# Where a Mamba-2 mixer's two scaled copies of its input are made: one engine for each, or one copy from the other

## The chip, the cores and the metric

One core of one Trainium2 chip runs the whole program. The metric is the device time of one execution in microseconds. The engines are named as the profile names them: PE is TensorE (matmuls), PEld its weight loads, DVE is VectorE, ACT is ScalarE, POOL is GpSimd, SP is SyncE, which here only issues DMAs. Each engine works through its own list of instructions in order; semaphores tie the lists together.

## The reference

A token tensor x of 2 x 512 tokens by 512 features goes through a layer norm, a Mamba-2 block and a dense layer with LoRA experts, both with residuals. The change touches the Mamba-2 block alone, of which this is the core (128 heads of 64 channels, state of 128, 8 groups of B and C, chunks of 128 tokens):

```python
xch = (hs * dt[..., None])                                    # b, chunk, token, head, channel
A_cum = cumsum(dt * A)                                        # within a chunk
Y_diag = einsum("bzlhn,bzshn,bhzls,bzshp->bzlhp", Cc, Bc, L, xch)
decay_states = exp(A_cum[..., -1:] - A_cum)
states = einsum("bzlhn,bhzl,bzlhp->bzhpn", Bc, decay_states, xch)
Y_off = einsum("bzlhn,bzhpn,bhzl->bzlhp", Cc, prev, exp(A_cum))
Y = Y_diag + Y_off + hs * D
g = Y * silu(gate)                                            # then a norm by group, and out_proj
```

So `hs`, the convolved input, is needed in two scaled forms with tokens on the partitions: times dt for the diagonal part (the kernel's `xdt`), and times dt and the decay for the states (the kernel's `xdecay`).

## The kernel before

The work is cut into 64 units k of 128 channels (two heads), 8 to a group g; j = k mod 8 is called the position of a unit here. `body(g, last)` exists on every engine and writes out, unit after unit, the order of its work. All weights are split in a high and a low part and multiplied in three passes.

**PE** in the body of unit k: `later_outs` of unit k-1 (out projection into the second half of the banks, column blocks c = 2 and 3), `project` of the next unit's x into x_bank, `states(k)` (L825, from `xdecay`), `diagonal(k)` (L836, from `xdt` and `scores`), `project` of the next gate into g_bank, `carry(k)` (L843, from `state`), out projection c = 0 and 1. At positions 4 and 5 a projection of the next group's B or C comes on top.

**DVE** in the same body: `score` for both batches (L1267), `to_decayed` (L1339), at positions 5 and 6 three `bc_tap` instead of the scores (those were done at the end of the body before), `add_outs` c = 2, 3 (L1361), at position 7 `keep_bc`, then `y_low_part` (L1251), at positions 1 to 3 part of the group norm (`normed_out`, L1365: 2, 3 and 3 of them), three `tap` of the next unit (L1235), `carried_state` (L1276, L1281), `turn_blocks` (L1324), `skip` (L1297), `carry_part` (L1292), `add_carry` (L1304, which releases POOL's gate product and, by `y_sum`, the loads of `grown`), `add_outs` c = 0, 1.

**How hs gets its tokens onto the partitions.** `turn_blocks(k+1)` transposes 32x32 blocks of `hs` into the tile `quads`; SP stores that tile to DRAM (`store_blocks`, L715, 512 KB) and loads it back in four DMAs in another order of partitions (`load_quads`, L721), which completes the transpose. From `quads` POOL makes `xdt` (`to_heads`, L1532, 2 instructions of 128x512) and DVE makes `xdecay` (`to_decayed`, L1339, 4 instructions of 128x192). Both wait for the same four loads (`moved`). The table that `xdecay` is multiplied by holds decay times dt; POOL makes that product once in the prologue (L277).

**SP** in the body of unit k: weights and sums for later units, then `store_blocks`, `load_quads`, `load_grown` (L708, four DMAs of 96 KB, held until `y_sum` of unit k), more weights.

**POOL** in the body of unit k: `to_heads`, low part of a weight tile (L1507), `add_squares` (L1515), low part of the out weights (L1551), one or two low parts, `gated` (L1521) for both batches.

Of the kernel before, what the change touches and what calls it, by code (L numbers as in the profile page):

```python
# [148 lines left out]
def prologue(nc, sem, banks, x_high, x_low, mixed, ident, causal, eps_col, buffers, loads, counts, x_tokens, w_dt,  # L149
# [14 lines left out]
    with ExitStack() as early:  # L164
# [32 lines left out]
         decay_exp, decay_ready) = (  # L197
# [3 lines left out]
                             "grown_ready", "chunk_ready", "decay_exp", "decay_ready"))  # L201
# [57 lines left out]
        def gpsimd(pool):  # L259
            pool.memset(ident[:], 0.0).then_inc(ident_ready, 1)  # L260
            pool.memset(causal[:], 1.0).then_inc(ident_ready, 1)
            pool.memset(eps_col[:], NORM_EPS).then_inc(ident_ready, 1)
            pool.memset(ones[:], 1.0).then_inc(ident_ready, 1)
            pool.wait_ge(ident_ready, 2)
            pool.affine_select(out=ident[:], in_=ident[:], compare_op=ALU.not_equal, fill=1.0, base=0,
                               pattern=[[-1, P]], channel_multiplier=1).then_inc(ident_ready, 1)
            pool.affine_select(out=causal[:], in_=causal[:], compare_op=ALU.is_ge, fill=0.0, base=0,
                               pattern=[[1, P]], channel_multiplier=-1).then_inc(causal_ready, 1)
            pool.wait_ge(wdt_ready, 1)
            pool.tensor_tensor(wdt_low[:], wdt[:], wdt_high[:].bitcast(F32), ALU.subtract).then_inc(wdt_ready, 1)  # L270
# [75 lines left out]
        def scalar(s):  # L346
# [77 lines left out]
            def growth(b):  # L424
                s.wait_ge(sums_ready, b + 1)
                s.activation(grown[:, b], sums[:, b], ACT.Exp).then_inc(grown_ready, 1)
                for c in range(CHUNKS):
                    at = slice(c * P, (c + 1) * P)
                    op = s.activation(decay[:, b, at], sums[:, b, at], ACT.Exp, bias=sums[:, b, at.stop - 1:at.stop],
                                      scale=-1.0)  # L430
                op.then_inc(decay_exp, 1)
                s.wait_ge(grown_ready, b + 1)
                s.activation(chunk_decay[:, b], grown[:, b, P - 1::P], ACT.Copy).then_inc(chunk_ready, 1)
# [169 lines left out]
def mixer(nc, first, banks, x_high, x_low, mixed, ident, causal, eps_col, buffers, loads, counts, w_in, conv_bc,  # L603
# [13 lines left out]
    with ExitStack() as ctx:  # L617
# [60 lines left out]
        blocks = quads[:].rearrange("p a b c i -> p (a b c i)")  # L678
# [8 lines left out]
        def _(sp):  # L687
# [23 lines left out]
            def store_blocks(k):  # L711
# [33 lines left out]
            def body(g, last):  # L745
                for j in range(UNITS):
# [59 lines left out]
        def _(pe):  # L806
# [231 lines left out]
        def _(s):  # L1038
# [24 lines left out]
            def tap0(g, q, k):  # L1063
# [3 lines left out]
                reached(s, skip_added, k - 1)  # L1067
                s.activation(hs[:, q % 2], x_bank[:], ACT.Identity, scale=cols[:, q, TAPS - 1:TAPS],  # L1068
# [158 lines left out]
        def _(v):  # L1227
# [79 lines left out]
            def first_heads(b):  # L1307
                v.wait_ge(tables_in[b][0], 16)
                v.wait_ge(turned, b + 1)
                by_head = head_bank[b].rearrange("p (c r d) -> p c r d", c=CHUNKS, r=PAIR)  # L1310
                col = table_of(DECAY, b, 0)[:, :, 0:LATER].rearrange("p r c -> p c r")
                v.tensor_tensor(xdecay[:, b], by_head[:, 0:LATER],
                                col.unsqueeze(3).to_broadcast([P, LATER, PAIR, HEAD_DIM]), ALU.mult)\
                 .then_inc(xdecay_ready, 1)
                col = table_of(DT, b, 0).rearrange("p r c -> p c r")
                v.tensor_tensor(xdt[:, b], by_head,
# [3 lines left out]
            def turn_blocks(k):  # L1320
                v.wait_ge(hs_ready, k + 1)
                reached(v, xdt_ready, PAIR * k)
                reached(v, xdecay_ready, BATCH * k)
                v.transpose(blocks.rearrange("p (m n i) -> p n m i", m=QUADS, i=QUAD),  # L1324
# [3 lines left out]
            def to_decayed(g, q, k):  # L1328
# [3 lines left out]
                for b in range(BATCH):  # L1332
                    v.wait_ge(states_added, BATCH * (k - 1) + b + 1)
                    if q % HALF == 0:
                        v.wait_ge(tables_in[b][q // HALF], 16 * (g + 1))
                    col = table_of(DECAY, b, q)[:, :, 0:LATER]
                    for r in range(PAIR):
                        parts = quads[:, r * PER_HEAD:(r + 1) * PER_HEAD, b, 0:LATER]
                        op = v.tensor_tensor(xdecay[:, b, :, r], parts.rearrange("p h c i -> p c h i"),  # L1339
                                             col[:, r].unsqueeze(2).to_broadcast([P, LATER, HEAD_DIM]), ALU.mult)  # L1340
                    op.then_inc(xdecay_ready, 1)
# [76 lines left out]
            def body(g, last):  # L1418
                for j in range(UNITS):
# [6 lines left out]
                    if last or j not in (5, 6):  # L1426
                        for b in range(BATCH):
# [23 lines left out]
                    if ahead:  # L1451
                        turn_blocks(k + 1)
                        skip(j, k)
# [47 lines left out]
        def _(pool):  # L1501
# [21 lines left out]
            def to_heads(g, q, k):  # L1523
                for m in range(QUADS):
                    pool.wait_ge(moved[m], 16 * k)
                pool.wait_ge(diag_done, BATCH * k)
                if q % HALF == 0:
                    for b in range(BATCH):
                        pool.wait_ge(tables_in[b][q // HALF], 16 * (g + 1))
                for r in range(PAIR):  # L1530
                    col = tables[:, :, q // HALF, DT, PAIR * (q % HALF) + r]
                    pool.tensor_tensor(xdt[:, :, :, r],  # L1532
                                       quads[:, r * PER_HEAD:(r + 1) * PER_HEAD].rearrange("p h b c i -> p (b c) h i"),
                                       col.unsqueeze(3).to_broadcast([P, BATCH, CHUNKS, HEAD_DIM]), ALU.mult)\
                        .then_inc(xdt_ready, 1)

            def body(g, last):
                for j in range(UNITS):
# [3 lines left out]
                    if k > 0:  # L1542
                        to_heads(g, j, k)
# [71 lines left out]
```

## Time and profile before

| | |
|---|---|
| time, median of 3 runs | 1668.6 us (1667.11 to 1671.77) |
| the profiled execution's own time | 1671.77 us |
| its span, first to last instruction | 1670.1 us |
| PE busy | 94% of the span |
| DVE busy | 91% |
| ACT busy | 69% |
| POOL busy | 48% |
| mean granted TensorE clock | 0.982 of full speed |

Busy shares count time inside instructions, waiting for a port included. In a timeline, rows of one line that follow each other closely are merged (x4: four instructions), and a bracket at the end tells how long the engine sat idle before the row and what released it.

### The profile page before, as it was taken

Reading aid. Unit: us, or ns where it says so; the run is one execution under the profiler, and the core shown is the slowest. Engines: PE = TensorE matmul, PEld = TensorE weight load, DVE = VectorE, ACT = ScalarE, POOL = GpSimd, SP = SyncE. Lnnn points to the kernel's source line nnn. Section 1 sums busy time; section 2 is a strip of 40 time slices with the busy share of each in tenths; the row PEclk is TensorE's granted clock in tenths of the full one; section 3 lists DMA queues with packets and bytes.
Section 4 is the critical chain, followed back from the end, with each engine's and each line's share of the span. In section 5 each row is a group of like instructions: output and inputs, shape, how many; then the busy total and the mean of one; then the engine's idle time right before and its main releaser. Section 6 shows DMA issues by size and latency. Waiting matters only on the chain.

```text
span 1670.1 us, 26401 instructions
## 1 busy us (share of the span) xinstructions
PE 1564.6 (94%) x9072; PEld 1312.1 (79%) x9072; DVE 1520.4 (91%) x2175; ACT 1144.4 (69%) x2020; POOL 798.5 (48%) x535
## 2 busy tenths in 40 slices
PE   7899999999998999899998989989899999989978
PEld 5678778787887878788787778877788787878867
DVE  7799799999999889998999889898999989999987
ACT  5987577666776758775776667756577667767733
POOL 2255454545554545455545454454544554545540
PEclk9999999999999999999999999999999999999989
DMA  4564344444443435444443434433435434444321
GB/s 152 200 207 144 118 148 148 134 127 146 145 152 124 133 127 161 131 135 145 137 154 113 142 114 151 150 122 127 128 126 162 144 113 149 147 138 133 126 67 51
DMA packets 132277, 228.42 MB, mean 137 GB/s; under 512 B 28080, under 2 KB 76720, under 8 KB 131888
## 3 DMA queue, kind: packets, MB, share of 16 engines
q1 hardware_dynamic: 132144, 226.74, 42.1%
q8 instruction: 73, 1.20, 0.3%
q14 instruction: 60, 0.49, 0.1%
HBM read 187.87 MB, written 38.80 MB: 136 GB/s over the span
## 4 chain that ended last, share of the span: by engine, by line
DVE 32%; PE 28%; issue 14%; DMA 12%; POOL 9%; ACT 2%; SPq 2%; DVEq 0%; POOLq 0%; ACTq 0%
DMA blocks_dram<-quads 6%; DVE xdecay L1339 5%; DVE hs L1235 5%; DMA quads<-blocks_dram 5%; DVE mixed L1365 5%; POOL w_low L1507 3%; DVE state L1281 3%; DVE scores L1267 3%; DVE y_low L1251 2%; DVE acc L1361 2%; PE head_bank L843 2%; SPq L721 2%; POOL square_sum L1515 2%; PE d_bank L836 2%; POOL xdt L1532 2%
## 5 line engine op out<-in xcount | busy, mean ns | idle before, releaser
L1521 POOL TENSOR_TENSOR y<-y,gate 128x512 f32<-128x512 f32 x128 | 211.5, 1672 | 297.0 <-DVE y L1304 297.0
L1507 POOL TENSOR_TENSOR w_low<-raw,w_high 128x512 fp32r<-128x512 f32 x139 | 187.8, 1351 | 326.1 <-ACT w_high L1046 326.1
L1056 ACT ACTIVATE scores<-scores,tables 128x128 f32<-128x128 f32 x1024 | 311.8, 388 | 0.0
L1235 DVE SCALAR_TENSOR_TENSOR hs<-x_bank,cols,hs 128x1022 f32<-128x1022 f32 x189 | 241.3, 1277 | 11.7 <-ACT hs L1068 7.1
L814 PE MATMUL g_bank<-x_high,w_high 128*128 128x512 f32 x624 | 251.2, 403 | 0.0
L1339 DVE TENSOR_TENSOR xdecay<-quads,tables 128x192 f32<-128x192 f32 x252 | 185.7, 795 | 70.1 <-DMA quads<-blocks_dram 69.2
L815 PE MATMUL g_bank<-x_low,w_high 128*128 128x512 f32 x624 | 243.3, 390 | 0.0
L816 PE MATMUL g_bank<-x_high,w_low 128*128 128x512 f32 x624 | 243.3, 390 | 0.0
L1532 POOL TENSOR_TENSOR xdt<-quads,tables 128x512 f32<-128x512 f32 x126 | 149.2, 1204 | 166.9 <-DMA quads<-blocks_dram 162.3
L1068 ACT ACTIVATE hs<-x_bank,cols 128x1024 f32<-128x1024 f32 x63 | 75.8, 1203 | 195.7 <-PE x_bank L816 141.7
L1267 DVE TENSOR_TENSOR scores<-scores,bc 128x1024 f32<-128x1024 f32 x128 | 206.6, 1652 | 0.8 <-ACT scores L1061 0.8
L814 PE MATMUL x_bank<-x_high,w_high 128*128 128x512 f32 x504 | 196.3, 390 | 2.2 <-issue 2.2
L816 PE MATMUL x_bank<-x_high,w_low 128*128 128x512 f32 x504 | 196.1, 389 | 0.0
L815 PE MATMUL x_bank<-x_low,w_high 128*128 128x512 f32 x504 | 196.1, 389 | 0.0
L843 PE MATMUL head_bank<-c_feat,state 128*128 128x128 f32 x768 | 113.3, 296 | 48.0 <-DVE state L1281 48.0
L843 PEld LDWEIGHTS head_bank<-c_feat,state 128*128 128x128 f32 x768 | 102.3, 203 | 66.4 <-DVE state L1281 63.3
L836 PE MATMUL d_bank<-scores,xdt 128*64 128x128 f32 x2048 | 130.3, 282 | 24.8 <-DVE acc L1361 24.8
L1080 ACT ACTIVATE hs<-hs 128x1024 f32<-128x1024 f32 x64 | 67.9, 1061 | 118.6 <-DVE hs L1235 117.2
L814 PEld LDWEIGHTS g_bank<-x_high,w_high 128*128 128x128 f32 x624 | 117.1, 188 | 33.5 <-issue 11.2
L1515 POOL TENSOR_TENSOR square_sum<-square_sum,gate 128x1024 f32<-128x1024 f32 x55 | 141.1, 2565 | 0.0
L836 PEld LDWEIGHTS d_bank<-scores,xdt 128*64 128x64 f32 x2048 | 114.6, 140 | 33.6 <-DVE acc L1361 27.4
L816 PEld LDWEIGHTS g_bank<-x_high,w_low 128*128 128x128 f32 x624 | 117.3, 188 | 25.6
(215 smaller groups left out, 3544.7 us busy)
## 6 DMA issues: line engine op xcount, KB each, us to landing
scores<-sums_dram SPq DMA_DIRECT2D x128, 512.0 KB, 4.8
raw<-w_in SPq DMA_DIRECT2D x144, 256.0 KB, 2.7
blocks_dram<-quads SPq DMA_DIRECT2D x63, 512.0 KB, 3.1
quads<-blocks_dram SPq DMA_DIRECT2D x252, 128.0 KB, 2.9
grown_rows<-grown_dram SPq DMA_DIRECT2D x256, 96.0 KB, 2.8
out_raw<-w_out SPq DMA_DIRECT2D x64, 256.0 KB, 3.1
mixed<-x SPq DMA_DIRECT2D x8, 256.0 KB, 4.4
out<-mixed SPq DMA_DIRECT2D x8, 256.0 KB, 2.0
```

The costliest lines, as they stand in the source:

```text
L814: pe.matmul(to, w_high[:, slot, k], x_high[:, b, k], start=(k == 0), stop=False)
L815: pe.matmul(to, w_high[:, slot, k], x_low[:, b, k], start=False, stop=False)
L816: mm = pe.matmul(to, w_low[:, slot, k], x_high[:, b, k], start=False, stop=(k == KT - 1))
L836: mm = pe.matmul(d_bank[r * HEAD_DIM:(r + 1) * HEAD_DIM, b, c * P:(c + 1) * P], xdt[:, b, c, r], scores[:, s, b, r, c], start=True, stop=True)
L843: mm = pe.matmul(head_bank[b][:, c * P:(c + 1) * P], state[:, b, c].rearrange("p r d -> p (r d)"), c_feat[:, b, (c + 1) * P:(c + 2) * P], ...
L1056: op = s.activation(at, at, ACT.Relu, bias=col[:, r, c:c + 1], scale=-1.0)
L1235: v.scalar_tensor_tensor(out=hs[:, q % 2, :, i:], in0=x_bank[:, :, 0:SEQ - i], scalar=cols[:, q, TAPS - 1 - i:TAPS - i], in1=hs[:, q % 2, ...
L1267: v.tensor_tensor(at, at, bc[:, b].rearrange("p c l -> p (c l)").unsqueeze(1) .to_broadcast([P, PAIR, SEQ]), ALU.mult).then_inc(scores_rea ...
L1339: op = v.tensor_tensor(xdecay[:, b, :, r], parts.rearrange("p h c i -> p c h i"), col[:, r].unsqueeze(2).to_broadcast([P, LATER, HEAD_DIM] ...
L1507: pool.tensor_tensor(w_low[:, slot], raw[:, slot], w_high[:, slot].bitcast(F32), ALU.subtract)\
L1521: pool.tensor_tensor(y[:, b], y[:, b], gate[:, q % 2, b], ALU.mult).then_inc(y_ready, 1)
L1532: pool.tensor_tensor(xdt[:, :, :, r], quads[:, r * PER_HEAD:(r + 1) * PER_HEAD].rearrange("p h b c i -> p (b c) h i"), col.unsqueeze(3).to ...
```

## The change

`xdt` is now made by DVE, from `quads`, by the two 128x512 instructions that POOL had. `xdecay` is made by POOL, no longer from `quads` but from `xdt`, times a table that holds the decay alone: two instructions, one for each batch, of 128x384. POOL's product in the prologue goes. The transposed blocks are no longer written into `quads` but into the half of `hs` that the unit before leaves free, so `turn_blocks(k+1)` moves behind `skip(k)`, and ACT's `tap0` waits for the store of the blocks. SP issues `load_grown` ahead of `load_quads`. In DVE's order the scores, `add_outs` c = 2 and c = 3 and (positions 5 and 6) the bc taps now come ahead of the work on `quads`.

```diff
@@ prologue, gpsimd
-            for b in range(BATCH):
-                pool.wait_ge(decay_exp, b + 1)
-                pool.tensor_tensor(decay[:, b], decay[:, b], dt[:, b], ALU.mult).then_inc(decay_ready, 1)
@@ mixer
-        blocks = quads[:].rearrange("p a b c i -> p (a b c i)")
+        def blocks_of(k):
+            return hs[:, (k - 1) % 2].rearrange("p b n -> p (b n)")
@@ sync
-                sp.dma_start(blocks_dram, blocks).then_inc(blocks_stored, 16)
+                sp.dma_start(blocks_dram, blocks_of(k)).then_inc(blocks_stored, 16)
             def load_quads(k):
                 sp.wait_ge(blocks_stored, 16 * k)
+                sp.wait_ge(xdt_ready, PAIR * k)
...
                         store_blocks(ahead[2])
-                        load_quads(ahead[2])
                         for b in range(BATCH):
                             load_grown(ahead[2], b)
+                        load_quads(ahead[2])
@@ tensor, states
-                if k == 0:
-                    pe.wait_ge(xdt_ready, b + 1)
@@ scalar, tap0
                 reached(s, skip_added, k - 1)
+                reached(s, blocks_stored, 16 * (k - 1))
@@ vector
             def turn_blocks(k):
                 v.wait_ge(hs_ready, k + 1)
-                reached(v, xdt_ready, PAIR * k)
-                reached(v, xdecay_ready, BATCH * k)
+                v.wait_ge(skip_added, k)
...
-            def to_decayed(g, q, k):
...
+            def to_heads(g, q, k):
                 for m in range(QUADS):
                     v.wait_ge(moved[m], 16 * k)
+                v.wait_ge(diag_done, BATCH * k)
+                v.wait_ge(xdecay_ready, BATCH * k)
...
+                for r in range(PAIR):
+                    col = tables[:, :, q // HALF, DT, PAIR * (q % HALF) + r]
+                    v.tensor_tensor(xdt[:, :, :, r],
+                                    quads[:, r * PER_HEAD:(r + 1) * PER_HEAD].rearrange("p h b c i -> p (b c) h i"),
+                                    col.unsqueeze(3).to_broadcast([P, BATCH, CHUNKS, HEAD_DIM]), ALU.mult)\
+                     .then_inc(xdt_ready, 1)
@@ vector, body
-                    if last or j not in (5, 6):
-                        for b in range(BATCH):
-                            score(g, j, k, b)
-                    if k > 0:
-                        to_decayed(g, j, k)
+                    if k > 2:
+                        add_outs(g, j - 1, (2,))
                     if j in (5, 6) and not last:
                         for i in range(1, TAPS):
                             bc_tap(i, 2 * (g + 1) + j - 5, j - 5)
+                    scores_here = last or j not in (5, 6)
+                    if scores_here:
+                        score(g, j, k, 0)
                     if k > 2:
-                        add_outs(g, j - 1, (2, 3))
+                        add_outs(g, j - 1, (3,))
+                    if scores_here:
+                        score(g, j, k, 1)
+                    if k > 0:
+                        to_heads(g, j, k)
...
                     if ahead:
+                        skip(j, k)
                         turn_blocks(k + 1)
-                        skip(j, k)
@@ gpsimd
-            def to_heads(g, q, k):
...
+            def decayed(q, k, b):
+                u = BATCH * k + b
+                pool.wait_ge(xdt_ready, PAIR * (k + 1))
+                reached(pool, states_added, u - 1)
+                col = table_of(DECAY, b, q)[:, :, 0:LATER].rearrange("p r c -> p c r")
+                pool.tensor_tensor(xdecay[:, b], xdt[:, b, 0:LATER],
+                                   col.unsqueeze(3).to_broadcast([P, LATER, PAIR, HEAD_DIM]), ALU.mult)\
+                    .then_inc(xdecay_ready, 1)
...
-                    if k > 0:
-                        to_heads(g, j, k)
+                    for b in range(BATCH):
+                        decayed(j, k, b)
```

## Rows read from the trace of the kernel before

**Rows 1.** the page, busy time of the engines.

```profile
PE 1564.6 (94%) x9072; PEld 1312.1 (79%) x9072; DVE 1520.4 (91%) x2175; ACT 1144.4 (69%) x2020; POOL 798.5 (48%) x535
```

**Rows 2.** the waits: waiting line <- releaser, total us, times, longest.

```profile
PE head_bank L843 <- DVE state L1281: 48.0, 43, 5.1
...
PE d_bank L836 <- DVE acc L1361: 24.8, 14, 3.0
...
PE head_bank L825 <- DVE xdecay L1339: 7.5, 4, 4.3
```

**Rows 3.** the timeline of DVE, body of unit 33 (start, us, what).

```profile
849.96 1.24 DVE L1324 STREAM_TRANSPOSE quads<-hs 128x1024 f32<-128x1024 f32 x1
...
853.22 1.01 DVE L1304 TENSOR_TENSOR y<-y,grown_rows 128x384 f32<-128x384 f32 x2
...
856.06 2.80 DVE L1267 TENSOR_TENSOR scores<-scores,bc 128x1024 f32<-128x1024 f32 x2
859.18 2.59 DVE L1339 TENSOR_TENSOR xdecay<-quads,tables 128x192 f32<-128x192 f32 x4 [0.32 <-issue]
861.69 1.27 DVE L1361 TENSOR_TENSOR acc<-d_bank,acc 128x512 f32<-128x512 f32 x2
862.89 1.27 DVE L1251 SCALAR_TENSOR_TENSOR y_low<-y,cols,y_high 128x1024 fp32r<-128x1024 f32 x1
```

**Rows 4.** the timeline of PE in the same body.

```profile
857.28 0.39 PE L875 MATMUL d_bank<-out_high,y_low 128*128 128x512 f32 x1
...
864.31 1.50 PE L825 MATMUL head_bank<-xdecay,b_tok 128*128 128x128 f32 x12
```

**Rows 5.** the timeline of the SP queue in the same body.

```profile
851.23 0.32 SPq L715 DMA_DIRECT2D blocks_dram<-quads  x1
854.31 1.93 SPq L721 DMA_DIRECT2D quads<-blocks_dram  x4
856.29 2.37 SPq L708 DMA_DIRECT2D grown_rows<-grown_dram  x4
```

**Rows 6.** loads of quads by tile, issue to landing.

```profile
DMA to landing us min/median/max: 2.4/2.9/5.3
```

**Rows 7.** lines by source: ns minimum/median/maximum, first and last start.

```profile
L1339 DVE TENSOR_TENSOR xdecay<-quads,tables x252: 343/1191/2546, 86.6 to 1604.4; 128x192 f32<-128x192 f32 x126
...
L1532 POOL TENSOR_TENSOR xdt<-quads,tables x126: 1043/1157/1553, 86.6 to 1600.6; 128x512 f32<-128x512 f32 x126
...
L1267 DVE TENSOR_TENSOR scores<-scores,bc x128: 1205/1372/2359, 68.4 to 1597.5; 128x1024 f32<-128x1024 f32 x128
```

**Rows 8.** the timeline of DVE and POOL after unit 37's bc taps.

```profile
969.51 3.23 DVE L1251 SCALAR_TENSOR_TENSOR y_low<-y,cols,y_high 128x1024 fp32r<-128x1024 f32 x1
...
969.28 2.38 POOL L1515 TENSOR_TENSOR square_sum<-square_sum,gate 128x1024 f32<-128x1024 f32 x1
```

**Rows 9.** the timeline, DVE in unit 34, PE in units 10 and 58.

```profile
887.80 6.26 DVE L1365 SCALAR_TENSOR_TENSOR mixed<-acc,g_rstd,mixed 128x512 f32<-128x512 f32 x3
...
310.63 0.94 PE L843 MATMUL head_bank<-c_feat,state 128*128 128x128 f32 x6 [3.21 <-DVE state L1281]
...
1502.51 1.80 PE L843 MATMUL head_bank<-c_feat,state 128*128 128x128 f32 x7 [4.38 <-DVE state L1281]
```

**Rows 10.** the timeline of unit 37: DVE, ACT and PE.

```profile
953.66 3.44 DVE L1267 TENSOR_TENSOR scores<-scores,bc 128x1024 f32<-128x1024 f32 x2
961.72 2.86 DVE L1339 TENSOR_TENSOR xdecay<-quads,tables 128x192 f32<-128x192 f32 x4 [4.62 <-DMA quads<-blocks_dram]
...
958.15 1.21 ACT L1075 ACTIVATE bc_conv<-g_bank,tap_bc 128x1024 f32<-128x1024 f32 x1 [4.37 <-PE g_bank L816]
...
969.05 1.97 PE L836 MATMUL d_bank<-scores,xdt 128*64 128x128 f32 x32 [1.50 <-DVE acc L1361]
```

**Rows 11.** windows at half clock, PE (length, busy, granted clock); first and sum.

```profile
312.00:315.40 3.40, 3.40 (x12) 0.54 0.39 157
...
sum 40.80, PE 37.97; mean PE 3.45
```

More of the change, by code:

```diff
@@ L196, in prologue @@
          sums_ready, grown_ready, chunk_ready,
-         decay_exp, decay_ready) = (
+         decay_ready) = (
             sem(n) for n in ("wdt_ready", "a_exp_ready", "a_ready", "dt_product", "z_ready", "abs_ready", "exp_ready",
@@ L200, in prologue @@
                              "log1p_ready", "softplus_ready", "dt_ready", "dta_ready", "sums_ready",
-                             "grown_ready", "chunk_ready", "decay_exp", "decay_ready"))
+                             "grown_ready", "chunk_ready", "decay_ready"))
         table_turned, table_ready, lora_ready, lora_product, dense_ready = (
@@ L430, in growth @@
                                       scale=-1.0)
-                op.then_inc(decay_exp, 1)
+                op.then_inc(decay_ready, 1)
                 s.wait_ge(grown_ready, b + 1)
@@ L1309, in first_heads @@
                 v.wait_ge(turned, b + 1)
[L1310 to L1314, printed above, removed]
                 col = table_of(DT, b, 0).rearrange("p r c -> p c r")
-                v.tensor_tensor(xdt[:, b], by_head,
+                v.tensor_tensor(xdt[:, b], head_bank[b].rearrange("p (c r d) -> p c r d", c=CHUNKS, r=PAIR),
                                 col.unsqueeze(3).to_broadcast([P, CHUNKS, PAIR, HEAD_DIM]), ALU.mult)\
@@ L1321, in turn_blocks @@
                 v.wait_ge(hs_ready, k + 1)
-                reached(v, xdt_ready, PAIR * k)
-                reached(v, xdecay_ready, BATCH * k)
-                v.transpose(blocks.rearrange("p (m n i) -> p n m i", m=QUADS, i=QUAD),
+                v.wait_ge(skip_added, k)
+                v.transpose(blocks_of(k).rearrange("p (m n i) -> p n m i", m=QUADS, i=QUAD),
                             hs[:, k % 2].rearrange("p b (c m i) -> p (b c) m i", c=CHUNKS, i=QUAD))\
                  .then_inc(blocks_turned, 1)
-            def to_decayed(g, q, k):
+            def to_heads(g, q, k):
                 for m in range(QUADS):
                     v.wait_ge(moved[m], 16 * k)
-                for b in range(BATCH):
-                    v.wait_ge(states_added, BATCH * (k - 1) + b + 1)
-                    if q % HALF == 0:
+                v.wait_ge(diag_done, BATCH * k)
+                v.wait_ge(xdecay_ready, BATCH * k)
+                if q % HALF == 0:
+                    for b in range(BATCH):
                         v.wait_ge(tables_in[b][q // HALF], 16 * (g + 1))
[L1336 to L1341, printed above, removed]
+                for r in range(PAIR):
[4 more added lines that the diff above has]
+                     .then_inc(xdt_ready, 1)
             def keep_bc(g, src):
@@ L1425, in body @@
                             first_heads(b)
-                    if last or j not in (5, 6):
-                        for b in range(BATCH):
-                            score(g, j, k, b)
-                    if k > 0:
-                        to_decayed(g, j, k)
+                    if k > 2:
+                        add_outs(g, j - 1, (2,))
                     if j in (5, 6) and not last:
@@ L1521, in gated @@
                 pool.tensor_tensor(y[:, b], y[:, b], gate[:, q % 2, b], ALU.mult).then_inc(y_ready, 1)
-            def to_heads(g, q, k):
[L1524 to L1535, printed above, removed]
+            def decayed(q, k, b):
[6 more added lines that the diff above has]
+                    .then_inc(xdecay_ready, 1)
             def body(g, last):
@@ L1541, in body @@
                     splits = splits_of(g, last, j)
-                    if k > 0:
-                        to_heads(g, j, k)
+                    for b in range(BATCH):
+                        decayed(j, k, b)
                     if last and j == UNITS - 1:
```

## The prediction

> **What bounds the kernel now.** I read the page first. PE is busy for 94% of the span and DVE for 91% [rows 1]; two engines so full can both be the bound, so the place of PE's idle time matters, not the shares. The waits give it: PE stands 48.0 us for `carry`, which waits for DVE's `state`, 24.8 us for `diagonal`, which waits for `acc`, and 7.5 us for `states`, which waits for `xdecay` [rows 2]. All three releasers are DVE. By position: seven units at position 2 hold 30.0 of the 48.0 (first and last: [rows 9]), where DVE's group norm comes on top; the 14 waits of `diagonal` are the units at positions 5 and 6, with the bc taps; most of the 7.5 is in the last unit (longest 4.3). Elsewhere PE runs through and DVE fits in behind it. The windows add a second loss: after the long waits the granted clock is at its lower level (1.2 of 2.4 GHz). Eleven such stretches hold 40.8 us, 37.97 of them busy [rows 11], so some 19 us more are lost. What a change in DVE's work can give is in these 99 us.
>
> **Why DVE is late there.** In unit 37 it has its scores at 957.10 and stands 4.62 us for `quads`, then does `xdecay` and only then the bc taps, though their input was ready at 958.15 + 1.21 = 959.4; the adds behind them let PE wait 1.50 [rows 10]. `xdecay` itself takes 2.59 to 2.86 for four instructions whose shortest is 0.343 [rows 3, 7, 10]: it runs beside POOL's `xdt` and their turns alternate. The same is seen in `y_low`: 3.23 us instead of 1.27, ending 1.1 behind the square sum of POOL that was running (971.66) [rows 3, 8]. So a DVE instruction with both inputs in SBUF and one of POOL exclude each other. The Trainium skill (SBUF — State Buffer, "Who interferes with whom") says the same of a DVE instruction with two SBUF inputs against a POOL instruction that reads SBUF, and that the order of issue decides who blocks.
>
> **The change part by part.** DVE loses four `xdecay`, 2.6 to 2.9 a unit. It gains two `xdt` of 512 elements. Not seen on DVE; bounds: 0.34 each (`xdecay`'s shortest, 192 elements) and POOL's 1.16 median [rows 7]. I take 0.65: `acc` has 512 elements and takes 1.27 for two [rows 3], and 192 at 0.34 with about 1 ns an element gives the same. POOL is idle then. So DVE saves 1.4 a unit, 90 us in all, but most of it lies behind PE.
>
> POOL loses two instructions of 1.04 to 1.16 and gains two of 384 elements, by elements 0.78 to 0.87; I take 0.85, upper bound 1.16 [rows 7]. They are no longer beside DVE's work but behind it: `states` now waits for quads, then DVE, then POOL. That is the price, and it must be walked.
>
> *A unit that follows PE (33).* The wait for c = 2 comes first now: its sixth matmul ends at 857.67 [rows 4]. Then add 0.6, score 1.13 (shortest 1.205, less the overlap), add 0.6, score 1.13, two `xdt` 1.25: 862.4. Before, DVE used the time from 856.06 to 857.67 for scores, so the order costs it 1.6 here, which eats the 1.4 saved. DVE has `y_low` next, already queued when the semaphore reaches POOL, so it goes first: 1.2, to 863.6. Then `decayed` 0.85 and 0.85 plus 0.1 of semaphore: 864.5 and 865.4. PE wants them at 864.31 and, half of 1.50 later, 865.06 [rows 4]. A new wait of 0.35. It holds at positions 0, 1 and 4, 24 units: +8. At position 7 `keep_bc`, with an input in PSUM, stands between and POOL goes first: 0.
>
> *The loads of the same unit.* `turn_blocks` goes behind `skip`, 1.16 later, ending at 852.4; the store lands 3.1 later, 855.5. `y_sum` of the first batch, the first of the two `add_carry`, is at 853.76 [rows 3]; the four `grown` issues take 2.37, to 856.2, the four of `quads` 1.93 [rows 5], the last landing 2.9 behind its issue at 857.7 [rows 6]: 860.6. DVE comes for them at 862.4 - 1.25 = 861.1. Hidden, with 0.5 to spare; without that, all of it is on the path. The `grown` loads themselves are wanted a body later. `tap0`'s new wait for the store is met some 8 us ahead. POOL's queue behind `decayed` (low parts) waits for ACT's `w_high` anyway.
>
> *Positions 5 and 6.* add 0.65 from 959.4, bc taps 3.85 (964.58 to 969.0 held them and an add [rows 10]), add 0.6, `xdt` 1.25: 965.8. Then `y_low` 1.2, `decayed` 0.85 twice, 0.1: 968.8. PE's `states` ran from 966.05 (969.05 less the 1.50 wait and 1.50 of work) and wants the second batch at 966.8: a wait of 2.0, in 14 units +28. The waits of `diagonal` go.
>
> *Position 2.* Three `normed_out`, each 0.75 alone, take 6.26, since each alternates with a low part or the square sum [rows 9]. Now two of them alternate with `decayed` (0.85) instead, and DVE starts about 1 earlier. The second batch is held by `y_low` and one `normed_out`: a wait of 1.7 at `states`; the taps come some 2 us earlier and leave 0.8 at `carry`. 2.5 in 7 units: +17.5, split, so that the clock mostly stays up.
>
> *Position 3.* As position 0 with one `normed_out` before the second `decayed`: 1.05, and in some units more behind it; I take 1.4, 8 units: +11.
>
> *The rest.* Last unit: `decayed` stands ahead of the square sum, 3 of its wait left; first unit +1: together +4. Three half-clock stretches left at 1.7: +5. The prologue's product (1.3 on POOL) goes; ACT's exponentials and table copies, not it, set that stretch: 0.
>
> *Sum.* Gone: 48.0 + 24.8 + 7.5 + 19 = 99.3. New: 8 + 28 + 17.5 + 11 + 4 + 5 = 73.5. Gain 26 against the profiled execution's own 1671.8 (span 1670.1), so 1646. That execution lies 3.2 above the median of the runs, so I forecast 1643.
>
> **The rivals.**
> *POOL gets its turn ahead of `y_low`.* For it: POOL's first `xdt` is released by the same loads as `xdecay` and soon sets DVE's pace [rows 7]. Against: there it did not stand behind a queued instruction. Then `decayed` is 1.2 earlier: the 8 at positions 0, 1, 4 go, 14 x 1.2 = 17 at positions 5 and 6, about 5 of clock: 30 more, 1613.
> *The loads come late: slower.* `quads` now queue behind four `grown` loads and a later transpose, with 0.5 to spare. A single load took up to 5.3 us in the trace against 2.9 in the middle [rows 6]. Every us past the 0.5 delays `xdt`, `decayed` and `states` in the 40-odd units that follow PE. It decides from 1.2 us of lateness on (0.7 x 40 = 28, the gain); 1.5 late gives 1643 + 40 = 1683. Against it: the issues are spaced as before, and 0.5 is enough for the median.
> *Nothing gained: the shared port takes it back.* `y_low` and `normed_out` now meet `decayed` where `xdecay` met `xdt`. If `decayed` takes the upper 1.16 and loses one more turn, `states` waits another 0.6 or so in all but position 7: 0.6 x 52 = 31 gives 1674; half of it 1658; a middle value 1668. The Trainium skill (Perfetto Trace Analysis, "Optimizing Scalar/DVE Operations") warns that moving operations between these two engines might not help, as they share an SBUF read port. Against it: the two are now in a chain, so `xdt` on DVE meets nobody, as `xdecay` at its shortest, 0.343, did [rows 7].
> *The change does nothing because PE is the bound.* Excluded: 99 us of PE's loss are released by DVE [rows 2, 11].
>
> **How the numbers follow.** Forecast 0.58 (own range 1628 to 1660), POOL first 0.12, loads late 0.12, port 0.16, others 0.02. A measurement here tells 0.3% (5 us) from no change. Faster: 0.56 + 0.12 + 0.06 of the port case = 0.74; same: 0.12; slower: 0.10 + 0.04 = 0.14. The range reaches from POOL first, 1613, to 1670, which leaves the late loads and the worse half of the port case outside.
>
> **What the profile after would show.** `xdt` on DVE at 0.65 each, no wait ahead of it except at positions 2 and 3; `y_low` directly behind it at 1.27 and `decayed` ending about 3 us behind `xdt`; PE's waits for `acc` gone, those for `state` down to under 15, and a new wait of `states` for POOL of some 50 us, 2 us at positions 5 and 6; half-clock stretches down from 11 to about 3. It is wrong if DVE waits for `quads` in most units, if `y_low` takes over 2 us in most, or if `states` waits over 1 us at positions 0, 1 and 4.

## The result and the profile after

The changed kernel takes 1695.72 us (median of 4 runs, 1694.08 to 1696.83) where the kernel before takes 1670.18 (4 runs, 1667.11 to 1672.76): ratio 1.0153, interval 1.0131 to 1.0175. It is 1.5% slower; 1643 was forecast, and 1670 was the end of the range. The profiled execution took 1687.36, 8 us under the median, so the traces show some 16 of the 25 us.

Its page (busy time of the engines, beside [rows 1]) and its waits (beside [rows 2]):

```profile
PE 1570.0 (93%) x9072; PEld 1311.4 (78%) x9072; DVE 1376.5 (82%) x2047; ACT 1149.9 (68%) x2020; POOL 758.2 (45%) x535
```
```profile
PEld head_bank L823 <- POOL xdecay L1526: 106.9, 61, 5.5
...
PE head_bank L823 <- POOL xdecay L1526: 83.8, 57, 5.1
...
DVE xdt L1332 <- DMA quads<-blocks_dram: 49.8, 32, 3.1
```

DVE lost 144 us of work. PE's waits for `state` (48.0) and `acc` (24.8) are gone altogether, and in their place stands one of 83.8 us at `states`, for POOL. DVE itself waits 49.8 us for `quads`, with all done that its list puts ahead of `xdt`. So it is no longer the amount of DVE's work that holds PE, but a chain of loads, DVE and POOL.

Unit 33 is the unit that the prediction walked. Its SP queue and its DVE after, beside [rows 3, 5]:

```profile
872.67 0.32 SPq L714 DMA_DIRECT2D blocks_dram<-hs  x1
875.03 2.56 SPq L707 DMA_DIRECT2D grown_rows<-grown_dram  x4
877.69 1.95 SPq L721 DMA_DIRECT2D quads<-blocks_dram  x4
```
```profile
878.97 0.69 DVE L1355 TENSOR_TENSOR acc<-d_bank,acc 128x512 f32<-128x512 f32 x1 [1.56 <-PE d_bank L873]
...
881.31 1.21 DVE L1266 TENSOR_TENSOR scores<-scores,bc 128x1024 f32<-128x1024 f32 x1
882.84 1.29 DVE L1332 TENSOR_TENSOR xdt<-quads,tables 128x512 f32<-128x512 f32 x2 [0.31 <-DMA quads<-blocks_dram]
884.05 1.28 DVE L1250 SCALAR_TENSOR_TENSOR y_low<-y,cols,y_high 128x1024 fp32r<-128x1024 f32 x1
```

The order and the costs are as walked but for one thing: the reserve of 0.5 us for the loads is not there, `xdt` waits 0.31. The store landed at 875.52, but the first load of `quads` was issued at 877.69, behind the four of `grown`. One unit later the loads are late by more (SP, DVE, POOL and PE of unit 34):

```profile
897.31 0.32 SPq L714 DMA_DIRECT2D blocks_dram<-hs  x1
898.67 2.38 SPq L707 DMA_DIRECT2D grown_rows<-grown_dram  x4
901.16 1.95 SPq L721 DMA_DIRECT2D quads<-blocks_dram  x4
```
```profile
903.20 1.21 DVE L1266 TENSOR_TENSOR scores<-scores,bc 128x1024 f32<-128x1024 f32 x1
906.35 1.29 DVE L1332 TENSOR_TENSOR xdt<-quads,tables 128x512 f32<-128x512 f32 x2 [1.93 <-DMA quads<-blocks_dram]
```
```profile
907.72 3.06 POOL L1526 TENSOR_TENSOR xdecay<-xdt,tables 128x384 f32<-128x384 f32 x2 [6.20 <-DVE xdt L1332]
```
```profile
909.59 2.72 PE L823 MATMUL head_bank<-xdecay,b_tok 128*128 128x128 f32 x11 [1.97 <-POOL xdecay L1526]
```

DVE has its scores at 904.41 and stands 1.93 us; PE then stands 1.97. Here the store landed at 900.46, only 0.70 before the first load was issued, and the last of the four landed at 906.06, 4.90 behind that issue. From the trace of units 8 to 55 (six for each position, us), relative to the moment when PE is ready for `states`. That moment is taken where PE's next matmul would have started, some 0.17 before the end that the profile gives the last one, so these waits are 0.17 longer than the brackets of the rows:

| position | 0 | 1 | 2 | 3 | 4 | 5, 6 | 7 |
|---|---|---|---|---|---|---|---|
| scores end | -3.0 | -3.0 | -3.0 | -2.8 | -2.8 | -9.4 | -3.0 |
| last load of `quads` landed | -2.35 | -3.2 | -1.4 | -1.4 | -1.5 | -6 | -4.0 |
| wait of the first batch | 1.2 | 0.4 | 2.2 | 2.2 | 2.0 | 1.7 | 0 |
| from the store's landing to the first load's issue | 1.3 | 2.3 | 1.3 | 1.3 | 1.3 | 0 | 2.8 |

Position 1, the one that was walked, is nearly the best of all. Two operations that no trace of before had, by source:

```profile
L1332 DVE TENSOR_TENSOR xdt<-quads,tables x126: 680/685/694, 90.2 to 1619.8; 128x512 f32<-128x512 f32 x126
...
L1526 POOL TENSOR_TENSOR xdecay<-xdt,tables x128: 831/1282/1922, 68.0 to 1621.3; 128x384 f32<-128x384 f32 x128
```

`xdt` never meets POOL (680 to 694 ns). `xdecay` alone takes 0.83. The first of a unit takes 1.81 in the median: it is released while `y_low` is next in DVE's list, and ends 0.7 us behind it. The second takes 0.84, and 1.28 at positions 2 and 3, where it runs beside `normed_out`. The runs e2 and e12 below take `y_low` away, and the first one takes 0.84 there.

### The profile page after: what moved, and what is told of

It reads as the page before. It is cut to its first block, busy times and chain, and to the rows that moved or that the text cites. A ratio compares the mean times of both kernels' runs of the same rounds, so it can differ in the third digit from the quotient of the medians.

```text
span 1685.6 us, 26384 instructions
## 1 busy us (share of the span) xinstructions
PE 1570.0 (93%) x9072; PEld 1311.4 (78%) x9072; DVE 1376.5 (82%) x2047; ACT 1149.9 (68%) x2020; POOL 758.2 (45%) x535
## 4 chain that ended last, share of the span: by engine, by line
issue 55%; POOL 36%; PE 7%; ACT 1%; DVE 0%; DMA 0%; SPq 0%; POOLq 0%; ACTq 0%; DVEq 0%
POOL w_low L1505 9%; POOL xdecay L1526 8%; POOL square_sum L1513 8%; POOL y L1519 6%; POOL out_low L1544 5%; PE head_bank L823 0%; PE d_bank L834 0%; DMA alog<-a_log 0%; PE head_bank L298 0%; PE g_bank L814 0%; PE g_bank L884 0%; PE d_bank L903 0%; PE g_bank L816 0%; PE head_bank L903 0%; PE d_bank L904 0%
## 5 line engine op out<-in xcount | busy, mean ns | idle before, releaser
L1526 POOL TENSOR_TENSOR xdecay<-xdt,tables 128x384 f32<-128x384 f32 x128 | 165.7, 1314 | 478.5 <-DVE xdt L1332 468.4
L1519 POOL TENSOR_TENSOR y<-y,gate 128x512 f32<-128x512 f32 x128 | 179.5, 1423 | 272.0 <-DVE y L1303 272.0
L823 PE MATMUL head_bank<-xdecay,b_tok 128*128 128x128 f32 x768 | 120.4, 308 | 90.8 <-POOL xdecay L1526 83.8
L823 PEld LDWEIGHTS head_bank<-xdecay,b_tok 128*128 128x128 f32 x768 | 104.3, 207 | 119.0 <-POOL xdecay L1526 106.9
L1266 DVE TENSOR_TENSOR scores<-scores,bc 128x1024 f32<-128x1024 f32 x128 | 174.6, 1375 | 1.4 <-ACT scores L1059 1.4
L1513 POOL TENSOR_TENSOR square_sum<-square_sum,gate 128x1024 f32<-128x1024 f32 x55 | 137.4, 2499 | 0.0
L815 PEld LDWEIGHTS g_bank<-x_low,w_high 128*128 128x128 f32 x624 | 117.3, 188 | 22.7 <-issue 0.2
L834 PE MATMUL d_bank<-scores,xdt 128*64 128x128 f32 x2048 | 134.8, 288 | 0.0
L1355 DVE TENSOR_TENSOR acc<-d_bank,acc 128x512 f32<-128x512 f32 x94 | 64.6, 687 | 83.0 <-PE d_bank L873 83.0
L1059 ACT ACTIVATE scores<-scores 128x1024 f32<-128x1024 f32 x128 | 128.6, 1053 | 0.7
```

Source lines behind the costliest of these rows:

```text
L815: pe.matmul(to, w_high[:, slot, k], x_low[:, b, k], start=False, stop=False)
L823: mm = pe.matmul(head_bank[b][:, c * P:(c + 1) * P], b_tok[:, b, c], xdecay[:, b, c].rearrange("p r d -> p (r d)"), start=True, stop=True)
L834: mm = pe.matmul(d_bank[r * HEAD_DIM:(r + 1) * HEAD_DIM, b, c * P:(c + 1) * P], xdt[:, b, c, r], scores[:, s, b, r, c], start=True, stop=True)
L1266: v.tensor_tensor(at, at, bc[:, b].rearrange("p c l -> p (c l)").unsqueeze(1) .to_broadcast([P, PAIR, SEQ]), ALU.mult).then_inc(scores_rea ...
L1513: pool.tensor_tensor(square_sum[:], square_sum[:], gate[:, q % 2], ALU.add).then_inc(square_added, 1)
L1519: pool.tensor_tensor(y[:, b], y[:, b], gate[:, q % 2, b], ALU.mult).then_inc(y_ready, 1)
```

## The experiments

Each ran on one chip with the kernel before; ratios are to that, with 95% intervals. In us they are worked out at 1670.

| | kernel | ratio | interval |
|---|---|---|---|
| | changed kernel | 1.0153 | 1.0131 to 1.0175 |
| e1 | changed, quads loaded first | 0.9752 | 0.9732 to 0.9773 |
| e2 | changed, y_low ahead of xdt | 0.9948 | 0.9929 to 0.9968 |
| e3 | before, grown loaded first | 1.0941 | 1.0912 to 1.0969 |
| e4 | before, new order on DVE | 0.9692 | 0.9671 to 0.9714 |
| e5 | e4, grown loaded first | 1.0278 | 1.0245 to 1.0312 |
| e6 | e4, blocks in hs, turn behind skip | 0.9807 | 0.9789 to 0.9826 |
| e7 | before, only the bc taps moved | 0.9723 | 0.9703 to 0.9744 |
| e8 | e1, xdt between the bc taps | 0.9579 | 0.9550 to 0.9608 |
| e9 | changed, grown of one batch first | 0.9852 | 0.9828 to 0.9876 |
| e10 | changed, blocks in quads, turn ahead of skip | 1.0119 | 1.0089 to 1.0149 |
| e11 | e8, blocks in quads, turn ahead of skip | 0.9532 | 0.9512 to 0.9553 |
| e12 | e11, y_low behind the first tap | 0.9461 | 0.9430 to 0.9492 |

**e1.** The changed kernel with SP's old order of loads.

```diff
                         store_blocks(ahead[2])
+                        load_quads(ahead[2])
                         for b in range(BATCH):
                             load_grown(ahead[2], b)
-                        load_quads(ahead[2])
```

> The changed kernel with one edit: SP issues load_quads ahead of load_grown again. Theory A (the loads come late): in the changed kernel's trace the scores end 3.0 us before PE is ready for states, but xdt starts only 0.3 us behind the landing of the last load of quads, 0.1 to 2.5 us later at positions 0 to 4, and SP issues those loads about 2.2 us behind the store's landing, because the four loads of grown come in between. The swap gives that back: xdt starts at the end of the scores at positions 0, 1 and 4 and at most 0.5 us later at 2 and 3, the wait of states for POOL falls from 84 us to about 50, and the time falls by 30 to 40 us, to 1655 to 1665. Theory B (POOL behind y_low is the price, the loads only fill time that is lost anyway): under 10 us of gain, 1687 to 1696.

It gives 4.0% back, some 67 us, where theory A had 30 to 40. Its waits and unit 34 (SP and DVE):

```profile
PEld head_bank L823 <- POOL xdecay L1526: 62.4, 64, 4.8
PE head_bank L823 <- POOL xdecay L1526: 39.9, 40, 4.4
...
DVE xdt L1332 <- DMA quads<-blocks_dram: 5.2, 6, 1.2
```
```profile
860.75 0.32 SPq L714 DMA_DIRECT2D blocks_dram<-hs  x1
863.84 1.74 SPq L721 DMA_DIRECT2D quads<-blocks_dram  x4
865.63 2.37 SPq L707 DMA_DIRECT2D grown_rows<-grown_dram  x4
```
```profile
866.68 1.21 DVE L1266 TENSOR_TENSOR scores<-scores,bc 128x1024 f32<-128x1024 f32 x1
868.31 1.29 DVE L1332 TENSOR_TENSOR xdt<-quads,tables 128x512 f32<-128x512 f32 x2 [0.42 <-DMA quads<-blocks_dram]
```

`quads` is now issued the moment the store has landed; DVE's wait for it falls from 49.8 to 5.2, and the positions 2, 3 and 4 wait 0.3 to 0.6 us for POOL, not 2. The loads themselves are quicker too: in unit 34 the last lands 4.18 us behind the first issue, not 4.90, and over the positions 0 and 2 to 4 the medians are 4.2 here and 4.8 to 5.1 in the changed kernel. Each load by itself, from issue to landing, in the changed kernel and in e1:

```profile
DMA to landing us min/median/max: 2.5/3.0/4.7
```
```profile
DMA to landing us min/median/max: 2.4/2.8/4.1
```

So of the 1.5 us by which unit 34's loads land later, relative to PE, in the changed kernel, about half is the queue and half the longer way to landing. What makes the loads slower was not tried.

The profiled spans differ by 67.3 (1685.6 and 1618.3). The wait of PE's weight loads gives 44.5 of them. The clock gives most of the rest, some 17: in the changed kernel's middle part it was at the lower level (1.2 of 2.4 GHz) eleven times, each after a wait at `states`, beside eleven stretches in [rows 11]; first, one more and sum, and the windows of e1 for the same part:

```profile
93.80:97.20 3.40, 3.40 (x23) 0.50 0.15 51
...
909.60:913.00 3.40, 3.40 (x18) 0.50 0.00 0
...
sum 37.40, PE 37.01; mean PE 3.36
```
```profile
60.00:1080.00 1020.00, 994.52 (x5891) 1.00 0.45 146
1080.00:1100.00 20.00, 18.34 (x108) 0.91 0.43 138
1100.00:1550.00 450.00, 439.83 (x2601) 1.00 0.42 139
```

One stretch is left in e1, so some 17 us of the gain are clock: (37.4 - 3.4) / 2.

**e3 and e5.** The same order of loads in the kernel before, and in it with DVE's new order.

```diff
                         store_blocks(ahead[2])
-                        load_quads(ahead[2])
                         for b in range(BATCH):
                             load_grown(ahead[2], b)
+                        load_quads(ahead[2])
```

> The kernel before with one edit: SP issues load_grown ahead of load_quads. Theory A: quads land 1.5 to 2.2 us later at positions 0 to 4 and 7, DVE and POOL wait for them, and most of it reaches PE where its reserve was under that: 20 to 40 us slower than before, 1690 to 1710. Theory B: the reserve that was there holds it, within 8 us of before, 1670 to 1678.

> The kernel before with DVE's order of the changed kernel and with grown loaded first; its engines, its transposed blocks in quads. It fills the square of order and load order, whose other corners are 1664.0 (neither), 1819.8 (grown first) and 1612.6 (order). Theory A1 (the four loads of grown simply come between, about 2.2 us on a path that has 1 to 2 us of reserve in the new order): 50 to 90 us slower than the order alone, 1662 to 1702, near what the same swap cost in the changed kernel (73). Theory A2 (the cost of grown first is the same 156 us wherever the blocks go through quads, since the store then also waits): 1760 to 1775.

e3 is 157 us slower than before, four times what theory A gave; e5 is 98 slower than e4, a little over A1. `grown` first costs in all three pairs, and more in these two, where `xdecay` is DVE's and the transpose the early one. The early transpose is part of it: the store has landed 2.2 to 2.4 us before the loads of `quads` are issued at positions 0 to 4 (medians); in the changed kernel it is 1.3 at all of these but position 1. The clock is another part: its mean in the profiled executions is 0.958 in e3 for 0.982 before, and 0.969 in e5 for 0.987 in e4, by my estimate 46 of the 157 us and 32 of the 98. Two waits of e3:

```profile
DVE xdecay L1339 <- DMA quads<-blocks_dram: 183.7, 63, 4.9
...
PE head_bank L843 <- DVE state L1281: 93.0, 63, 6.1
```

Before, DVE's wait was 69.2 us, 32 times; now it is met in all 63 units, and `xdecay` in the middle of DVE's list holds the taps, `state` and with them `y_sum`, which the next loads wait for. That this loop adds to the cost is argued, not shown by a run of its own.

**e9 and e10.** What does `grown` first cost through: its issue time ahead of `quads`, or the store that lands late anyway? e9:

```diff
-                        for b in range(BATCH):
-                            load_grown(ahead[2], b)
+                        load_grown(ahead[2], 0)
                         load_quads(ahead[2])
+                        load_grown(ahead[2], 1)
```

e10, against the changed kernel (the store reads `quads` too):

```diff
-        def blocks_of(k):
-
-            return hs[:, (k - 1) % 2].rearrange("p b n -> p (b n)")
+        blocks = quads[:].rearrange("p a b c i -> p (a b c i)")
...
                 sp.wait_ge(blocks_stored, 16 * k)
-                sp.wait_ge(xdt_ready, PAIR * k)
...
-                v.wait_ge(skip_added, k)
-                v.transpose(blocks_of(k).rearrange("p (m n i) -> p n m i", m=QUADS, i=QUAD),
+                reached(v, xdt_ready, PAIR * k)
+                v.transpose(blocks.rearrange("p (m n i) -> p n m i", m=QUADS, i=QUAD),
...
-                        skip(j, k)
                         turn_blocks(k + 1)
+                        skip(j, k)
```

> The changed kernel, with only the grown loads of the first batch ahead of load_quads and those of the second behind it: half the dose of the suspected cost. Four loads ahead cost 67 to 73 us (changed kernel against the same with quads first). Two of them take 1.1 to 1.3 of the 2.4 us of issue and do not wait for y_sum of the second batch. If the cost is the issue time and the wait ahead of quads (theory A) and grows evenly: half of it back, ratio to before about 0.993 to 1.000. If it only begins past a reserve of some 0.5 to 1 us: most of it back, ratio 0.980 to 0.990. If the mere order costs, whatever its length: ratio 1.010 or more.

> The changed kernel with the transposed blocks in quads again, so that turn_blocks stands ahead of skip and the store starts 1.16 us earlier; grown still first. If the loads of quads start when the grown loads are through, not when the store has landed (in the changed kernel's trace the store landed 2.2 us before the first load of quads was issued), this gives nothing: ratio 1.010 to 1.018. If the later transpose is on the path here as it was with quads first (19 us between 1612.6 and 1637.3, corrected for the kernel before of each run), ratio about 1.004.

Half the dose leaves a quarter of the cost: 0.9752, 0.9852, 1.0153. The cost is past a reserve, as the second theory had it, and steeper beyond. But the trace of e9 shows that this quarter is not the wait in the queue. At positions 0 and 2 to 6 its loads of `quads` are issued 0.02 us behind the store's landing, as in e1 (35 of 36 units, 0.15 in the other), since two issues of `grown` fit in ahead of it. Still the last load lands 4.6 to 5.1 us behind the first issue at positions 0 and 2 to 4 (medians), not 4.2, and DVE waits for it at positions 2 to 4. So `grown` ahead of `quads` costs in two ways: slower loads, which two of the four bring already, and at positions 0 and 2 to 4 the wait in the queue, which in these two kernels only the changed one has. e10 starts the store 1.16 us earlier and moves the ratio by 0.0034, and the two intervals overlap. There the loads are issued 2.4 us behind the store's landing at positions 2 to 4: with `grown` first that landing hardly matters.

**e4, e7 and e6.** The other edits in the kernel before. e4 is the new list of DVE, with `to_decayed` where the changed kernel has `to_heads`; e7 is one move:

```diff
+                    if j in (5, 6) and not last:
+                        for i in range(1, TAPS):
+                            bc_tap(i, 2 * (g + 1) + j - 5, j - 5)
                     if k > 0:
                         to_decayed(g, j, k)
-                    if j in (5, 6) and not last:
-                        for i in range(1, TAPS):
-                            bc_tap(i, 2 * (g + 1) + j - 5, j - 5)
                     if k > 2:
                         add_outs(g, j - 1, (2, 3))
```

e6 against e4, with the store and the transpose's output by `blocks_of(k)`:

```diff
-        blocks = quads[:].rearrange("p a b c i -> p (a b c i)")
+        def blocks_of(k):
+
+            return hs[:, (k - 1) % 2].rearrange("p b n -> p (b n)")
...
                 sp.wait_ge(blocks_stored, 16 * k)
+                sp.wait_ge(xdt_ready, PAIR * k)
+                sp.wait_ge(xdecay_ready, BATCH * k)
...
+                reached(s, blocks_stored, 16 * (k - 1))
...
-                reached(v, xdt_ready, PAIR * k)
-                reached(v, xdecay_ready, BATCH * k)
+                v.wait_ge(skip_added, k)
...
-                        turn_blocks(k + 1)
                         skip(j, k)
+                        turn_blocks(k + 1)
```

> The kernel before with one edit: DVE's order of the changed kernel (add_outs c = 2, bc taps or first scores, add_outs c = 3, second scores, then to_decayed); engines, store and loads as before. By the walk of the prediction positions 5 and 6 gain about 2 to 3 us each, since the bc taps fill the wait for quads, and positions 2 and 3 lose about 1 us each, since add_outs c = 2 waits for PE: 15 to 25 us faster, 1645 to 1655. If the bc taps do not fill the wait, or the wait for c = 2 costs as much at the other positions, no gain: 1668 to 1680.

> The kernel before with one part of the new order: at positions 5 and 6 the three bc taps go ahead of to_decayed; scores and adds stay. Before, DVE stood idle for quads there for 3.4 to 4.6 us while the input of the taps was ready, and PE then waited 24.8 us for acc and about 9 us for state. If the bc taps are the whole gain of the order (51 us): 1612 to 1620. If the interleaving of add_outs and scores has its own share, by keeping the first score clear of POOL's gate product: 1625 to 1645.

> The kernel before with DVE's order of the changed kernel and the transposed blocks in the free half of hs, so that turn_blocks comes behind skip; quads loaded first, xdecay on DVE and xdt on POOL as before. Between the order alone (1612.6) and the changed kernel with quads first (1622.4) lie two edits, this one and the swap of engines. Theory C (the swap of engines is what costs, by the chain xdt, y_low, decayed): within 4 us of 1612.6. Theory D (the later transpose costs: quads land 1.2 us later, of a reserve of 1.1 to 2.2 us at DVE): 1620 to 1628, and the swap of engines costs nothing.

The order of DVE alone gives 51 us, twice the upper figure; the bc taps alone give 46 of them. PE's waits for `acc` are gone in both, those for `state` fall from 48.0 to 25.6 and 30.9. The interleaving of adds and scores is worth the 5 us left, or nothing: the intervals overlap. The later transpose costs 19 us (0.9692 to 0.9807), some 8 of them by the clock (mean granted 0.987 and 0.982): theory D for the place of the loss. The changed kernel with `quads` first (e1), which adds the swap of engines, is 9 us faster than e6. That gain is in the clock. Its mean goes from 0.982 in e6 to 0.996 in e1, by my estimate (0.018 of 1635.7 us, 0.004 of 1618.3) 23 us less lost, more than the whole gain, while PE's waits of over 0.3 us sum to 60 us in the one and 61 in the other. e6 has seven waits of 2.9 to 3.9 us for `state` at position 2; most waits of e1 are of 1.5 us or less. So the swap is a small gain in these kernels, a few long waits turned into many short ones, and the later transpose that came with it costs twice that.

**e2.** The changed kernel with `y_low` ahead of `xdt`.

```diff
+                    if prev and ahead:
+                        y_low_part(prev[1], prev[2])
                     if k > 0:
                         to_heads(g, j, k)
                     if j == UNITS - 1 and not last:
                         keep_bc(g + 1, g_bank)
-                    if prev and ahead:
-                        y_low_part(prev[1], prev[2])
```

> The changed kernel with one edit: DVE does y_low ahead of xdt, so that decayed on POOL finds no DVE instruction of two SBUF inputs before it. Theory B: each wait of states falls by up to the 1.2 us that y_low held POOL: 14 x 1.2 at positions 5 and 6, and at positions 0 to 4 as well, since there DVE stood idle for quads where y_low now goes: 40 to 50 us, to 1645 to 1655, and the first decayed of a unit falls from 1.8 us to 0.85. Theory A alone: y_low fills DVE's idle time at positions 0 to 4, but the loads still set the start of xdt there, so only part comes back; positions 5 and 6 gain nothing more than xdt is delayed: under 15 us, 1680 to 1690.

34 us faster, between the two theories. The first `xdecay` of a unit takes 0.84 in the median, as theory B had it. The wait falls at positions 0, 2, 3 and 4 (1.2, 2.2, 2.2, 2.0 to 0.4, 1.4, 0.9, 0.35), because `y_low` fills time that DVE lost to the loads, and rises a little at 5 and 6 (1.7 to 1.9), where DVE had no such time. Both causes are in it, and by my estimate some 14 us of clock: three stretches at the lower level in the middle part, not eleven, at 1.7 each.

**e8, e11 and e12.** A faster version. e8 is e1 and the first of these edits, e11 is e8 and the edit of e10, e12 is e11 and the second:

```diff
                     if j in (5, 6) and not last:
                         for i in range(1, TAPS):
                             bc_tap(i, 2 * (g + 1) + j - 5, j - 5)
+                            if i == 1:
+                                to_heads(g, j, k)
```
```diff
                     if ahead:
                         for i in range(1, TAPS):
                             tap(i, *ahead)
+                            if i == 1 and prev:
+                                y_low_part(prev[1], prev[2])
```

> The changed kernel with quads first (1622.4), and at positions 5 and 6 xdt made between the first and the second bc tap, where quads have landed (5.8 to 6.4 us before PE is ready). decayed then ends some 1.5 us before PE wants it, and the wait of 1.66 us at states in 14 units goes. If that wait is on the path: 1622.4 - 14 x 1.7 = about 1599. If it is given back, because add_outs c = 3 and y_low come later and hold diagonal and the taps: 1612 to 1622.

> The fastest so far (quads first, xdt between the bc taps, ratio 0.958) with turn_blocks ahead of skip again. In that kernel quads land 0.1 to 0.3 us before DVE takes them at positions 2, 3 and 4 and 1 us or more before at 0 and 1, so DVE's own work sets xdt almost everywhere. If so, little: 0 to 6 us, ratio 0.954 to 0.958. If the store's start still matters as with xdecay on DVE: 15 us or more, ratio 0.949 or less.

> The same kernel as e11 and y_low moved behind the first tap of the next unit, so that nothing of DVE with two SBUF inputs stands behind xdt and the first decayed runs alone, except for normed_out at positions 2 and 3. The first decayed then takes 0.85 instead of 1.8, and the waits of states left (0.2, 0.2, 0.4, 0.8, 0.9 us and 0.1 to 0.6 more for the second batch at positions 0 to 4, 2 to 3 us a group counted over 8 units) go: 10 to 20 us faster than e11. Rival: y_low then comes 1.3 us later, delays the second and third tap and state by 1.2, and carry waits where it did not: no gain or 5 us slower.

e8: the wait at positions 5 and 6 was on the path; 1.7% for 14 waits of 1.7 us. e11: another 8 us, between its two forecasts, and the intervals just touch (19 from e6 back to e4, so what the early transpose is worth depends on the list around it); since only DVE reads `quads` now, the transpose into it needs no wait for POOL, and quads land 1.1 to 1.9 us earlier at positions 2 to 4. e12: the first `xdecay` of a unit runs alone, its median falls from 1.81 in e11 to 0.84, and the ratio to 0.9461, 5.4% under the kernel before; PE is busy for 98% of the span. By source and on the page:

```profile
L1524 POOL TENSOR_TENSOR xdecay<-xdt,tables x128: 835/842/1921, 68.6 to 1510.6; 128x384 f32<-128x384 f32 x128
```
```profile
PE 1539.2 (98%) x9072; PEld 1296.6 (82%) x9072; DVE 1372.4 (87%) x2047; ACT 1143.4 (73%) x2020; POOL 778.1 (49%) x535
```

## Why the prediction was wrong

**What bounds the kernel: right.** The waits that DVE released were the loss, and order alone took back 51 us (e4).

**Costs of the two operations: right.** `xdt` 0.685 each for 0.65, a lone `decayed` 0.83 for 0.85, `y_low` first and 1.28, `decayed` ending 2.7 us behind `xdt` in unit 33 and 3.1 in unit 34, for 3. That agrees with the Trainium skill (SBUF — State Buffer, "Who interferes with whom"): the lock follows the order of issue. The Trainium skill (Perfetto Trace Analysis, "Optimizing Scalar/DVE Operations") warns that a move between these two engines might not help. Here it gave 9 us (e6 to e1), all of it in the clock.

**The loads: the step that failed.** "Hidden, with 0.5 to spare" put the loads of `quads` into the sum at nothing. It was worked out for unit 33, at position 1, and used for all. Even there the reserve was nothing: the issues of `grown` took 2.56 for 2.37, the last load 3.34 for 2.9. At positions 2, 3 and 4 group norm work (`normed_out`) stands ahead of the taps in the body before, so the transpose, its store and `y_sum` all come later: `y_sum` 8.8 us ahead of PE's `states`, not 10.5. With `quads` first (e1) the loads there land only 0.2 to 0.3 us before DVE has its scores in the mean, against 2.0 at position 1, so there was no reserve to spend. `grown` first then adds 1.3 us in the queue and 0.6 to 0.8 of slower loads (medians). The last load lands 1.4 us before PE wants `states`, with 3.3 us of work still to come. I gave this rival 0.12 and tied it to a chance slowness of the loads; both parts come in nearly every unit of these positions. The 5.3 us that it rests on are no load's either: [rows 6] count the store of the blocks with the loads, the store's longest is 5.3 and that of the loads 4.4. Its price, 40 us for 1.5 late, was too low too: e1 shows 67, with some 17 of clock that the price did not have. Two of the prediction's own signs of being wrong came, the second in part: DVE waits for `quads` in 32 of 63 units, and `states` waits 1.2 and 2.0 us at positions 0 and 4.

**Positions 5 and 6: right.** A wait of 1.7 for the 2.0 forecast, at the place forecast, and those of `acc` gone. **Positions 2 and 3:** the waits for `state` went entirely, but `states` waits 2.2 and some 0.6 more for the second batch, for 1.7 and about 1.0. **Positions 0, 1, 4:** 1.2, 0.4 and 2.0 for 0.35 each; with `quads` first 0.2, 0.1 and 0.55.

**The later transpose.** Taken as hidden; 19 us with the engines of before (e4 to e6), 8 with the new ones and `xdt` between the bc taps (e11 to e8), both with `quads` first; with `grown` first it is all but hidden, by the worse delay (e10).

**The clock.** Three half-clock stretches were forecast, eleven came in the middle part, behind waits at `states` of 1.97 to 4.44 us, as many as the waits for `state` and `acc` had brought before.

**The sum.** Added in the order in which the runs join (before, e4, e6, e1, changed): order -51, transpose +19, engines -9, `grown` first +67, which is +26, and 25.5 measured. It closes by construction; added in another order the transpose and the engines might share their 10 us otherwise, as the 8 us of e11 suggest. Without `grown` first it is -41 where I forecast -26.

## What to carry to other kernels

A reserve read in one unit is that unit's. Where bodies differ by position, walk the one in which the released wait comes latest, and set every transfer on a chain against the semaphore that really starts it: a queue hands the wait of one transfer to all behind it. When several edits come together, price each as if it stood alone; here one line in the order of DMA issues was worth more than everything else. Compare not only the sum of PE's waits but their lengths and the granted clock: e6 and e1 have the same sum and differ by what the clock lost. And fill an engine's wait with ready work of its own before moving work to another engine: the bc taps gave 46 us without any operation changing hands.

## What was not expected of the hardware

The shortest wait at `states` with a stretch at the lower clock behind it was 1.97 us in the changed kernel (909.6: granted 0.50 for 3.4 us, and twelve matmuls of 128 columns in 2.93 us for 1.50). The length of the wait alone does not decide it. Five others at the same place in the same execution, of 1.98, 2.10, 2.24, 2.78 and 2.09 us, left the clock at 1.00, while in e1 one of 1.35 with another of 0.31 behind it was enough. In the kernel before, a wait of 2.17 us at `diagonal` was enough and five of 1.98 to 2.46 were not. What decides it was not tried.
